# One DRAM row a partition for x, ctx and the tables, two loads moved to ScalarE's queue, and one maximum moved behind a top-k

## What was changed

The host lays out x, ctx and the tables anew. One load of x brings one position tile, 4 KB for each partition in one piece (before: two loads of 2 KB pieces a tile). One load of ctx brings one half of the channels for both position tiles, 4 KB in one piece (before: two pieces of 2 KB). The tables become four arrays: the forward tables are one load of 2 KB a partition (before: two loads of 1 KB, the second issued behind x), and the others are rows of their own. ScalarE issues the identity and the two gates ahead of its first work. SyncE now issues ctx's second half ahead of the loads of units 2 to 4, and the aggregation tables behind the swaps of `swap_held(0)`. VectorE takes the third unit's maximum not ahead of `correlations(0)` but in its next `weights(7)`, behind the first top-k and `products(1)`.

```diff
-        ck = part(2 * D).rearrange("p (t d) -> p t d", t=NT)
+        ck = part(2 * D).rearrange("p (h t c) -> p h t c", h=2, t=NT)
...
-            for h in range(2):
-                c = slice(h * HALF, (h + 1) * HALF)
-                sp.dma_start(ck[:, :, c], c_d[:, :, c]).then_inc(ctx_in[h], 16)
-                if h == 0:
-                    sp.dma_start(const[:, 0:C_FWDS], io["const"][:, 0:C_FWDS]).then_inc(fwd_in, 16)
-                    for t in range(NT):
-                        for half in range(2):
-                            d = slice(half * HALF, (half + 1) * HALF)
-                            sp.dma_start(xl[:, t, d], x_d[:, t, d]).then_inc(x_in[t][half], 16)
-                    sp.dma_start(const[:, C_FWDS:C_FWDU], io["const"][:, C_FWDS:C_FWDU]).then_inc(fwds_in, 16)
-                    load(0)
-                    load(1)
-                    sp.dma_start(ident[:, :], io["const"][:, C_IDENT:C_END]).then_inc(const_in, 16)
-                    sp.dma_start(const[:, C_FWDU:C_AGG], io["const"][:, C_FWDU:C_AGG]).then_inc(const_in, 16)
-            for n, name in enumerate(("g_x", "g_f")):
-                sp.dma_start(gates[:, n:n + 1], io[name].partition_broadcast(P)).then_inc(gate_in, 16)
-            for u in range(2, RMS_LOAD):
-                if u == GU_SLOTS:
-                    sp.dma_start(const[:, C_AGG:C_IDENT], io["const"][:, C_AGG:C_IDENT]).then_inc(agg_in, 16)
-                load(u)
-                if u == GU_SLOTS:
-                    swap_keys()
-                    swap_held(0)
+            sp.dma_start(ck[:, 0], io["ctx"][0]).then_inc(ctx_in[0], 16)
+            sp.dma_start(const[:, 0:C_FWDU], io["fwd"]).then_inc(fwd_in, 16)
+            for t in range(NT):
+                sp.dma_start(xl[:, t, :], io["x"][:, t, :]).then_inc(x_in[t], 16)
+            load(0)
+            load(1)
+            sp.dma_start(const[:, C_FWDU:C_AGG], io["inv"]).then_inc(const_in, 16)
+            sp.dma_start(ck[:, 1], io["ctx"][1]).then_inc(ctx_in[1], 16)
+            load(2)
+            load(3)
+            load(4)
+            swap_keys()
+            swap_held(0)
+            sp.dma_start(const[:, C_AGG:C_IDENT], io["agg"]).then_inc(agg_in, 16)
+            for u in range(5, RMS_LOAD):
+                load(u)
...
+            act.dma_start(ident[:, :], io["ident"]).then_inc(const_in, 16)
+            for n, name in enumerate(("g_x", "g_f")):
+                act.dma_start(gates[:, n:n + 1], io[name].partition_broadcast(P)).then_inc(gate_in, 16)
             keys(0)
...
             for t in range(NT):
+                dve.wait_ge(x_in[t], 16)
                 for c in range(2):
-                    dve.wait_ge(x_in[t][c], 16)
                     dve.bn_stats(bn[:, 0, t, c, :], xl[:, t, c * HALF:(c + 1) * HALF]).then_inc(stats_done, 1)
...
             weights(1)
             products(0)
-            weights(3)
+            weights(2)
             correlations(0)
...
                 if h == 0:
-                    pe.wait_ge(fwds_in, 16)
                     spectrum("ks", C_FWDS, kf, h)
```

More of the change, by code:

```diff
@@ L278, in program @@
         fwd_in = sem("fwd_in")
-        fwds_in = sem("fwds_in")
         const_in = sem("const_in")
@@ L285, in program @@
         u_swapped = [sem(f"u_swapped{h}") for h in range(2)]
-        x_in = [[sem(f"x_in{t}_{c}") for c in range(2)] for t in range(NT)]
+        x_in = [sem(f"x_in{t}") for t in range(NT)]
         ctx_in = [sem(f"ctx_in{h}") for h in range(2)]
@@ L422, in wait_emptied @@
             eng.wait_ge(bank_free[b], n + 1)
-        x_d = io["x"].rearrange("(t p) d -> p t d", p=P)
-        c_d = io["ctx"].rearrange("(t p) d -> p t d", p=P)
         wd_d = io["wd"].rearrange("(j p) i -> j p i", p=P)
@@ L458, in swap_held @@
                     wait_emptied(sp, "u", h, i)
-                last = ck[P - 1:P, 1, h * HALF:(h + 1) * HALF]
+                last = ck[P - 1:P, h, 1, :]
                 for dst, src in ((US[h][64:P, 1], US[h][0:64, 0]), (US[h][1:64, 1], US[h][65:P, 0]),
@@ L531, in fold_second @@
             def fold_second():
-                c = slice(HALF, D)
                 pool.wait_ge(ctx_in[1], 16)
-                for dst, src, reader in ((kf, ck[:, :, c], "ks"), (qf, qn, "q")):
+                for dst, src, reader in ((kf, ck[:, 1], "ks"), (qf, qn, "q")):
                     if reader == "q":
@@ L913, in _ @@
             for n in range(2):
-                fold(kf, ck[:, :, 0:HALF], n)
+                fold(kf, ck[:, 0], n)
             for t in range(NT):
+                dve.wait_ge(x_in[t], 16)
                 for c in range(2):
-                    dve.wait_ge(x_in[t][c], 16)
                     dve.bn_stats(bn[:, 0, t, c, :], xl[:, t, c * HALF:(c + 1) * HALF]).then_inc(stats_done, 1)
@@ L1172, in held @@
             def held(h):
-                last = ck[:, 1, h * HALF:(h + 1) * HALF].unsqueeze(1).broadcast_to([P, 2, HALF])
+                last = ck[:, h, 1, :].unsqueeze(1).broadcast_to([P, 2, HALF])
                 spectrum("u", C_FWDU, last, h)
@@ L1343 @@
     arrays["wgu_last"] = np.ascontiguousarray(np.concatenate([gate[whole:], up[whole:]], axis=0))
-    arrays["const"] = dft_constants()
+    tables = dft_constants()
+    for name, c0, c1 in (("fwd", 0, C_FWDU), ("inv", C_FWDU, C_AGG), ("agg", C_AGG, C_IDENT), ("ident", C_IDENT, C_END)):
+        arrays[name] = np.ascontiguousarray(tables[:, c0:c1])
+    arrays["x"] = np.ascontiguousarray(arrays["x"].reshape(B, NT, P, D).transpose(0, 2, 1, 3))
+    arrays["ctx"] = np.ascontiguousarray(arrays["ctx"].reshape(B, NT, P, 2, HALF).transpose(0, 3, 2, 1, 4)
+                                         .reshape(B, 2, P, NT, HALF))
     down = arrays["wd"]
```

## The computation

```python
def xattn(Q, K, V):                      # K = V = ctx
    corr = ifft(fft(q) * conj(fft(k))).real          # along L, per channel
    w, idx = top_k(corr, 11); w = softmax(w)
    for i in range(11):
        g = minimum(idx[..., i] + pos, L - 1)
        out = out + w[..., i] * take_along_axis(v, g)

def ffn(h):                              # weights and tokens rounded to int8
    x = rmsnorm(h) * rmsnorm_weight
    q, s = quant_act(x)                  # row maximum / 127, round
    gate = (q @ quant(Wg).T) * s * wsg
    up = (q @ quant(Wu).T) * s * wsu
    q2, s2 = quant_act(silu(gate) * up)
    return (q2 @ quant(Wd).T) * s2 * wsd

x = x + tanh(g_xattn) * xattn(layernorm(x), ctx, ctx)
x = x + tanh(g_ffn) * ffn(layernorm(x))
```

## Where the time went without the edit

| what | value |
|---|---|
| median of 2 runs | 209.66 us (208.16 to 211.16) |
| profiled execution | 210.24 us; span of the slowest core 208.2 us |
| spans of the 8 cores | 203.3 to 208.2 us, granted clocks 0.884 to 0.916 |
| busy: VectorE / TensorE | 172.8 us (83%) / 157.4 us (76%) |
| busy: GpSimd / ScalarE | 114.4 us (55%) / 107.3 us (52%) |
| row maxima on VectorE, L784 | 28 of them, 67.0 us |
| rounding on GpSimd, L520 | 43 of them, 1123 ns each, two for a gate and up unit |
| chain that ended last | VectorE 42%, TensorE 21%, DMA 10%, ScalarE 9% |

### One profiled run, no edit

The page is one execution under the profiler, slowest core; times in us unless marked ns, Lnnn a source line. Parts: engine busy times, 40 slices in busy tenths (PEclk is TensorE's granted clock), DMA queues, the critical chain, the costliest instruction groups (busy, mean ns, idle before and its releaser), DMA issues.

```text
span 208.2 us, 2902 instructions; the slowest of 8 cores (203.3 to 208.2 us)
## 1 busy us (share of the span) xinstructions
PE 157.4 (76%) x1036; PEld 108.5 (52%) x1036; DVE 172.8 (83%) x271; ACT 107.3 (52%) x146; POOL 114.4 (55%) x105
## 2 busy tenths in 40 slices
PE   0459696859569899990089969979999248779994
PEld 0213572336424444440047957869877146669883
DVE  0476849999999896999898897799999879999743
ACT  2024062674406593039364999862784747008860
POOL 0012495009888089991458889585898200058840
PEclk9999787979957999996556996999999957999999
DMA  5999886593840496099408999749999800001022
GB/s 109 314 252 251 295 300 186 128 362 96 287 145 0 107 364 236 0 335 304 168 5 313 298 316 347 218 172 332 294 364 308 319 2 0 3 0 28 27 79 75
DMA packets 9469, 40.29 MB, mean 194 GB/s; under 512 B 1394, under 2 KB 3826, under 8 KB 5744
## 3 DMA queue, kind: packets, MB, share of 16 engines
q1 hardware_dynamic: 9456, 40.11, 59.6%
HBM read 37.49 MB, written 1.05 MB: 185 GB/s over the span
## 4 chain that ended last, share of the span: by engine, by line
DVE 42%; PE 21%; DMA 10%; ACT 9%; issue 7%; POOL 6%; SPq 4%; DVEq 0%; POOLq 0%; ACTq 0%
DVE am L784 11%; DMA raw<-in_wgu 10%; PE work L1295 7%; PE work L1265 6%; DVE ws L801 3%; POOL stage L520 3%; DVE region L1069 3%; ACT wT L603 2%; DVE region L1025 2%; DVE region L1074 2%; PE work L1199 2%; ACT region L741 2%; PE work L1215 2%; DVE am L790 2%; DVE region L867 2%
## 5 line engine op out<-in xcount | busy, mean ns | idle before, releaser
L784 DVE TENSOR_REDUCE am<-raw 128x2 f32<-128x2048 f32 (+2 forms) x28 | 67.0, 2392 | 4.3 <-DMA raw<-in_wgu 3.5
L520 POOL TENSOR_SCALAR stage<-raw,rw 128x1024 int8<-128x1024 f32 x43 | 47.6, 1123 | 32.8 <-DVE rw L807 28.4
L603 ACT ACTIVATE wT<-slots 128x2048 bf16<-128x2048 int8 (+1 forms) x22 | 39.7, 1838 | 17.0 <-PE slots L1140 12.6
L1265 PE MATMUL work<-region,wT 128*128 128x256 bf16 (+1 forms) x352 | 44.1, 285 | 0.8 <-ACT region L745 0.8
L1265 PEld LDWEIGHTS work<-region,wT 128*128 128x128 bf16 (+1 forms) x352 | 35.9, 103 | 7.1 <-ACT region L745 1.6
L1158 PE MATMUL work<-region,const 128*128 128x512 f32 x28 | 19.5, 852 | 12.7 <-DMA const<-in_const 10.7
L1295 PE MATMUL work<-region 128*128 128x128 bf16 (+1 forms) x352 | 24.1, 220 | 2.7 <-DVE region L1074 2.6
L1295 PEld LDWEIGHTS work<-region 128*128 128x128 bf16 (+1 forms) x352 | 20.6, 98 | 6.3 <-DVE region L1074 4.0
L646 ACT ACTIVATE region<-work 128x512 f32<-128x512 f32 x18 | 10.5, 596 | 22.5 <-PE work L1158 19.7
L614 ACT ACTIVATE region<-slots 128x2048 bf16<-128x2048 int8 x8 | 15.0, 1873 | 8.2 <-PE slots L1146 8.2
L1158 PEld LDWEIGHTS work<-region,const 128*128 128x128 f32 x28 | 7.1, 270 | 22.6 <-DMA const<-in_const 12.3
(11 more groups left out here) (116 smaller groups left out, 242.0 us busy)
## 6 DMA issues: line engine op xcount, KB each, us to landing
raw<-in_wgu SPq DMA_DIRECT2D x21, 1024.0 KB, 8.0
raw<-in_wd SPq DMA_DIRECT2D x6, 1376.0 KB, 8.4
region<-in_wd SPq DMA_DIRECT2D x2, 1376.0 KB, 9.5
region<-in_ctx SPq DMA_DIRECT2D x2, 512.0 KB, 11.4
xl<-in_x SPq DMA_DIRECT2D x4, 256.0 KB, 7.8
region<-region SPq DMA_DIRECT2D x4, 256.0 KB, 5.5
out<-xl SPq DMA_DIRECT2D x7, 128.0 KB, 1.9
region<-in_w_rms SPq DMA_DIRECT2D x1, 512.0 KB, 5.9
```

What stands on the lines that cost most here:

```text
L520: pool.tensor_scalar(to[:, g * D:(g + 1) * D], raw_gu(u)[:, g, :], rw[:, u, g:g + 1], 1.0, ALU.mult, ALU.mult).then_inc(rounded_by_pool, 1)
L603: act.activation(wT[:, u % WT_SLOTS].rearrange("p g (b e) n -> p (g b) e n", e=QUAD)[:, 0:blocks], slot_bytes(at, 0, blocks), ACT.Copy).th ...
L784: dve.tensor_reduce(am[:, u, 0:n], src, AX_X, ALU.max, apply_absolute_value=True).then_inc(row_max_done, 1)
L1265: mm = pe.matmul(bank[0:n, g * L:(g + 1) * L], w, qT[:, k, :], start=(k == 0), stop=(k == NK - 1))
```

## Measured

The kernel now needs 2.3% more time.

The change is slower. The kernel took 214.13 us (median of 11 runs, 212.96 to 214.60) against 209.40 us before (median of 10), a ratio of 1.023 with a 95% interval of 1.019 to 1.026. On another chip it was measured again: 216.92 against 211.82 us, 1.024 (1.021 to 1.027). Both intervals lie above 1; only the second lies above 1.02 as a whole. In the profiled execution of the first measurement the spans of the 8 cores are 208.7 to 212.0 us, those of before 203.3 to 208.2.

The account below looks back on a forecast made before the run. The prediction took load waits to bound the first 30 us and VectorE's fixed order the rest. It summed 209.7 - 3.2 - 0.1 to about 206.4 us, a little less for smaller waits, and forecast 206.2 us, range 202.5 to 209.3.

Parts of the forecast that it names:

- By itself about zero: On VectorE, moving the third unit's maximum starts the first correlation 3.1 us earlier but costs 3.0 us behind the top-k.
- reach the end nearly whole: After the first 30 us VectorE's fixed order has few gaps, so work reaching it earlier there should shorten the whole time.
- x and the first unit were to come 2 to 3 us earlier, and the products to start near 18 us: Fewer issues and longer pieces bring x and unit 0 forward; products start near 18 us, not 21.20, moving everything behind 3.2 us.
- The second forward table's wait: TensorE stood 2.49 us for this table, and the products waited 1.55 us; putting it in the first load removes that.
- The wait of 2.74 us for the third unit and the correlation at 32.24 us: VectorE waited 2.74 us for the third unit; its maximum and scales held the first correlation to 32.24 us, 3 us behind the data.
- The case against: Third unit rounded 8 us later, VectorE stands about 6 us at the seventh, transposes held: about 212 us; slower by over 2%: 0.07.

## Afterwards

### Why the prediction was wrong

It forecast 206.2 us, in a range of 202.5 to 209.3, and gave slower by over 2% a chance of 0.07. The kernel took 214.13 us, 2.3% more than before. The main cause is that the third raw unit is rounded late. A unit is a block of feed-forward weights, 1 MB here, of which VectorE takes the row maxima before GpSimd rounds it and TensorE transposes it. TensorE, which takes its work in a fixed order, stood 10.3 us for the third one on every core, ahead of the transposes of the first half's softmax weights. With the old order on VectorE and only that rounding held back, the kernel took 217.35 us, where the whole change took 216.92 and the kernel before 211.82 on the same chip.

- **"By itself about zero" was said of moving the maximum, and this step failed.** The sum was VectorE's alone: the first half's correlation comes 3.1 us earlier, the unit is paid for later with 3.0 us. The first part held in kind: with the maximum moved alone, the correlation started 2.1 us earlier (27.2 against 29.3 us, medians of the cores). That this should reach the end nearly whole did not hold: the last residual of the attention part started at 97.7 us there and at 93.1 before. For the maximum is the start of a chain: scales, GpSimd's rounding, TensorE's transposes. In the change the rounding of the unit starts at 43.19 us on core 4 and not at 28.88, some 14 us later. That moves the transposes of the softmax weights from 41.2 to 49.2 us, and with them the second half's inverse transform, which stands behind them in TensorE's order: VectorE's second correlation starts 30.2 us behind the first, before 26.9 (all medians of the cores). Moved alone, the maximum made the way from the first correlation to the last residual 70.6 us long, where it is 63.8 before and 69.6 with the whole change.
- **VectorE's own part was not zero either.** With the whole change but TensorE transposing the third unit only behind the spectra of the first half's softmax weights, the way from the first correlation to the last residual still took 66.8 us, 3.0 more than before. In its old place the maximum lay for the most part in time in which VectorE had to wait for TensorE's correlation anyway: with VectorE's order alone put back, the correlation started 8.8 us behind the products of the spectra, in the change 7.8, so that it lost some 1.0 of the 3.4 us that the unit took there. In the new place there is hardly such a wait. The two parts don't add up: while TensorE is held, VectorE waits for its spectra even behind the extra 2.6 us, 0.43 to 1.51 us on 7 of the 8 cores of the change. How much slower that kernel is than before as a whole stays open: 214.68 us against 211.05, with an interval of 0.3 to 3.5%.
- **x and the first unit were to come 2 to 3 us earlier, and the products to start near 18 us: this failed.** The statistics of x ended at 13.1 us, before at 12.4, and the products of the spectra started at 20.7 us, before at 19.2, medians of the 8 cores. Three issues fewer stand ahead of the first unit, but only x's own were saved on the way to x: its first load was issued at 1.62 us, before at 1.73. Fewer issues and longer pieces did not move more: over the 8 cores the transfers of the first 16 us were 3.54 to 3.92 MB before and 3.57 to 3.96 MB after. The answers on DMA issues for that stretch, of core 4, before:

```profile
DMA packets 1375, 3.66 MB, mean 229 GB/s; under 512 B 128, under 2 KB 384, under 8 KB 1152
...
raw<-in_wgu SPq DMA_DIRECT2D x4, 1024.0 KB, 12.4
```

  and after:

```profile
DMA packets 1227, 3.57 MB, mean 223 GB/s; under 512 B 384, under 2 KB 512, under 8 KB 1024
...
raw<-in_wgu SPq DMA_DIRECT2D x4, 1024.0 KB, 16.6
```

  SyncE issued the first two units 3.9 us earlier (2.57 against 6.51 us on that core), and they took 3.1 us longer to land (10.6 us before, 13.7 after, medians of the two); over the four unit loads of these rows it is 4.2 us. The Trainium skill says in DMA: Bandwidth & Descriptors, "Issuing engines are not separate DMA queues", that transfers started by any engine run on the same 16 DMA engines and interleave, and that more issuers save issue time only. The amounts moved in the first 16 us agree, 3.57 to 3.96 MB after against 3.54 to 3.92 before, though only three small loads changed their issuer. Whether x came no earlier because the earlier weight loads shared the engines was not settled: with the new loads alone and the second unit held until x had landed, x's statistics ended between 11.7 and 15.7 us on the 8 cores, and the kernel took 211.82 us against 211.05 before, ratio 1.013 (0.995 to 1.031).
- **The second forward table's wait was named rightly and was worth nothing.** The 2.49 us for which TensorE stood for it are gone, and on the slowest core TensorE waits 3.62 us for the folded queries instead. With the new loads alone the kernel is as fast as before, ratio 0.995 (0.986 to 1.004).
- **The wait of 2.74 us for the third unit and the correlation at 32.24 us were read on one core.** The wait is real on most of them: in the kernel before six of the 8 cores waited for that unit, 0.91 to 3.41 us, and two, 0 and 4, not at all. The late start was the slowest core's own: the median of the 8 cores was 29.3 us, and on core 4 28.71.
- **The case against named the right order and a wrong price.** It had TensorE's order hold back the weights' transposes, but took the rounding to come 8 us later, where it came 14 us later, and put the time, 212 us, on a late load of the seventh unit, about 6 us of waiting. That load kept VectorE 0.33 us on the slowest core and at most 0.81 us on the others; that its 212 us came near the 214.13 measured is luck. The hold on TensorE was the term that counted, and it was not priced: 10.3 us of standing, against which the timeline of before already showed a slack of 5.0 us (TensorE's wait ahead of the transposes on core 4 at 40.53 us). The lower clock behind the stand added to it: four transforms between the unit and the transposes took 3.62 us on core 4 at a granted clock of 0.50 (1.2 GHz), where they took 1.88 us at 1.00 (2.4 GHz) before.

The Trainium skill describes in Perfetto Trace Analysis, "Sequencer Loop", that an engine reads its next instruction and that this waits for its semaphores. The traces agree: the transposes of the softmax weights, whose inputs ScalarE had ready at 39.5 us on core 4 (its normalisation ran from 37.82 us for 1.70 us), started at 49.36 us, behind the unit that was waited for.

### What to carry to other kernels

Before a step is moved in one engine's order, follow its output through the orders of the other engines: what matters is which instruction behind a wait for it stands ahead of critical work, and how much slack that engine had there (here 5.0 us, for a delay of some 14). A step in a place where its engine waits anyway costs only what reaches beyond that wait (here some 1.0 of 3.4 us), and moved to a busy place it costs its whole length, even if the wait it leaves behind looks like a gain. Read such a wait on several cores: for the third unit it was between nothing and 3.41 us.

### What the runs showed that was not expected

VectorE's short operation on a unit's scales (128x2) takes 0.17 us in most places of this stretch and 2.15 to 2.17 us in one, on all 8 cores of the kernel before. On core 4:

```profile
48.05 0.17 DVE L801 TENSOR_SCALAR ws<-am 128x2 f32<-128x2 f32 x1
...
50.63 2.16 DVE L801 TENSOR_SCALAR ws<-am 128x2 f32<-128x2 f32 x1
```

It ends at 52.79 us, where the second of GpSimd's two key products ends (48.10 + 4.67 = 52.77), as if it waited for it. In the change the key products start later on this core (54.64 us), and the operation takes 0.17 us in this stretch, as on all cores but the slowest (2.33 us); so the change saves these 2 us, and they hide part of its loss ahead of the weighted spectra. It pays some of them back: the later key work on GpSimd now lies beside the second top-k, where a short operation (L859, 128x4) takes 1.18 us on core 4, before 0.46, and ends at 63.97 us, where GpSimd's products end (59.29 + 4.66 = 63.95). The Trainium skill says in SBUF — State Buffer, "SBUF: two separate sides", that VectorE and GpSimd share one pair of ports as an exclusive lock for certain operations, and that the later of two waits for the whole instruction of the other; the two ends agree with that, and no run here was made to test it.
